# GELU of two feed-forward layers kept as two fp16 parts, in token ranges of 512, with a listed order of events

**Trace summary.** The page is one execution under the profiler, slowest core; times in us unless marked ns, Lnnn a source line. Parts: engine busy times, 40 slices in busy tenths (PEclk is TensorE's granted clock), DMA queues, the critical chain, the costliest instruction groups (busy, mean ns, idle before and its releaser), DMA issues.

```text
span 398.4 us, 6021 instructions
## 1 busy us (share of the span) xinstructions
PE 361.1 (91%) x2157; PEld 174.6 (44%) x2157; DVE 307.9 (77%) x501; ACT 248.7 (62%) x433; POOL 150.2 (38%) x169
## 2 busy tenths in 40 slices
PE   7998969999999999999999979987987898877696
PEld 3643422222222222222234438855764464555485
DVE  7459998999999999999713446867999868999643
ACT  2573227999999999999997572323640453562431
POOL 4060079990000000000000023358687758847243
PEclk9999997999999999999999999998999588996899
DMA  7867643535000000000000000000000000000001
GB/s 199 265 108 124 144 97 64 116 62 112 2 1 2 1 2 1 2 2 1 1 2 1 2 0 2 0 2 0 2 1 2 0 0 2 26 1 2 26 2 53
DMA packets 14672, 14.22 MB, mean 36 GB/s; under 512 B 5235, under 2 KB 12979, under 8 KB 14454
## 3 DMA queue, kind: packets, MB, share of 16 engines
q1 hardware_dynamic: 12214, 11.70, 13.0%
q10 hardware_dynamic: 2176, 1.64, 1.4%
q0 software_dynamic: 256, 0.52, 0.8%
HBM read 5.40 MB, written 1.06 MB: 16 GB/s over the span
## 4 chain that ended last, share of the span: by engine, by line
PE 67%; DVE 23%; ACT 6%; issue 3%; POOL 1%; ACTq 0%; POOLq 0%; DVEq 0%
PE ps L1354 16%; PE ps L1340 14%; PE ps L1317 7%; PE ps L1494 7%; DVE mx L1051 4%; DVE s_wide L1152 4%; PE ps L1269 4%; PE ps L1483 3%; DVE xn L980 3%; PE ps L1468 3%; DVE pack L1141 3%; DVE stats L963 2%; PE ps L1529 2%; PE ps L1258 2%; PE ps L1299 2%
## 5 line engine op out<-in xcount | busy, mean ns | idle before, releaser
L869 ACT ACTIVATE pbuf<-ps,exp_scale 128x512 f32<-128x512 f32 x256 | 156.4, 693 | 15.9 <-PE ps L1340 12.8
L1051 DVE TENSOR_REDUCE mx<-ps 128x1 f32<-128x1024 f32 x128 | 150.2, 1218 | 9.9 <-PE ps L1317 6.7
L1340 PE MATMUL ps<-pack 64*128 64x512 f16 x256 | 87.9, 386 | 2.1 <-ACT pbuf L869 1.4
L1354 PE MATMUL ps<-pbuf,v_slot 128*32 128x512 f32 x512 | 69.1, 611 | 2.2 <-ACT pbuf L869 1.1
L1340 PEld LDWEIGHTS ps<-pack 64*128 64x128 f16 x256 | 23.2, 94 | 87.3 <-ACT pbuf L869 63.8
L1494 PE MATMUL ps<-w_nat,pack 128*128 128x256 bf16 x384 | 53.6, 286 | 1.8 <-POOL pack L719 1.8
L731 POOL TENSOR_TENSOR pbuf<-wT 128x1024 f32<-128x1024 f32 (+3 forms) x32 | 49.9, 1573 | 11.1 <-ACT wT L920 11.1
L1317 PE MATMUL ps<-pack 64*128 64x512 f16 x128 | 48.9, 385 | 5.0 <-DVE mx L1051 4.7
L719 POOL TENSOR_TENSOR pack<-pack 128x256 bf16<-128x256 f32 x64 | 42.0, 667 | 24.8 <-DVE pack L1141 24.8
L1317 PE MATMUL ps<-parts,pack 64*128 64x512 f16 x128 | 49.9, 395 | 0.0
L1141 DVE TENSOR_TENSOR pack<-pack 128x256 f32<-128x256 f32 x64 | 35.1, 558 | 18.1 <-ACT pack L914 18.0
(11 more groups left out here) (136 smaller groups left out, 389.0 us busy)
## 6 DMA issues: line engine op xcount, KB each, us to landing
w_nat<-in_L_ffn_w_dram SPq DMA_DIRECT2D x2, 1024.0 KB, 6.9
pack<-pack SPq DMA_DIRECT2D x3, 512.0 KB, 4.9
pack<-pbuf SPq DMA_DIRECT2D x20, 64.0 KB, 2.7
x_res<-in_L_attn_a_x_dram SPq DMA_DIRECT2D x4, 256.0 KB, 3.8
pack<-parts SPq DMA_DIRECT2D x16, 64.0 KB, 2.3
pack<-parts SPq DMA_DIRECT2D x32, 32.0 KB, 2.0
out_dram<-x_res SPq DMA_DIRECT2D x4, 256.0 KB, 2.1
w_nat<-in_L_attn_b_Wqkv_dram ACTq DMA_DIRECT2D x1, 768.0 KB, 6.4
```

Of the source, the lines that this page charges most:

```text
L869: act.activation(pbuf[:, c % 2, j, :], ps[:, b, :], ACT.Exp, scale=exp_scale[:, 0:1]).then_inc(drained[b], 1)
L1051: dve.tensor_reduce(mx[:, par, k:k + 1], ps[:, b:b + 2, :].rearrange("p b k -> p (b k)"), AX_X, ALU.max) \
L1340: pe.matmul(ps[:, b, :], k_group[0:ROWS, at, j, P * c:P * c + P].rearrange("p g t -> p (g t)"), q_rows[0:ROWS, at, qh, j, :].rearrange("p ...
L1354: ins = pe.matmul(ps[32 * j:32 * j + 32, PV_BANK, :], v_slot[:, qh, c, j, :], pbuf[:, c % 2, j, :], start=(c == 0), stop=(c == TT - 1))
```

**Old kernel.**

| what | value |
|---|---|
| median of 3 runs | 401.43 us (399.44 to 403.08) |
| the profiled execution, its own time | 400.46 us |
| its span in the trace | 398.4 us |
| mean granted TensorE clock | 0.953 |
| busy share: TensorE, VectorE, ScalarE, GpSimd | 91%, 77%, 62%, 38% |

**Computes.**

```python
def _L0_ffn_ref(x, w1, b1, w2, b2):
    w1q = _bit_quant(w1)          # scale, round, clip: in value -1, 0 or 1
    w2q = _bit_quant(w2)
    h = jnp.einsum('bsd,fd->bsf', x, w1q) + b1          # 256 -> 1024 features
    h = jax.nn.gelu(h, approximate=False)
    return jnp.einsum('bsf,df->bsd', h, w2q) + b2       # 1024 -> 256 features

x = x + attn_a(_layernorm(x), ...)      # softmax over 1024 tokens, 16 heads of 16
x = x + _L0_ffn_ref(_layernorm(x), ...)
x = x + attn_b(_layernorm(x), ...)      # softmax over the 16 heads of one token, causal in the head's number
x = x + _L0_ffn_ref(_layernorm(x), ...)
```

**Change tried.** The GELU is taken in place in PSUM. ScalarE multiplies it by a power of two of its own for each feature and writes fp16 (`g_hi`); VectorE forms the scaled GELU minus this part, also fp16 (`g_lo`), reading PSUM, and with it the bank of `h` comes free. The inverse power is multiplied into the second ternary weight, which stays bf16. `y_part` has two parts in place of three, and GpSimd's `g3` is gone. Each FFN has two ranges of 512 tokens in place of four of 256. A few small VectorE instructions find the powers. The sorted slots are replaced by one written list.

```diff
-RANGES = (((0, 2), (2, 2), (4, 2), (6, 2)), ((0, 2), (2, 2), (4, 2), (6, 2)))
+RANGES = (((0, 4), (4, 4)), ((0, 4), (4, 4)))
...
-KEPT = 3
-RANGE = 256
+KEPT = 4
+RANGE = 512
...
+TAIL_ORDER = (
...
+    ('x_rest', 3, 3), ('res_pair', 1, 0), ('h', 1, 1, 0), ('res_pair', 1, 1), ('h', 1, 1, 1), ('h', 1, 1, 2), ('gelu', 1, 1, 1),
+    ('g_hi', 1, 1, 0), ('h', 1, 1, 3), ('g_hi', 1, 1, 1), ('g_lo', 1, 1, 0), ('h', 1, 1, 4), ('h', 1, 1, 5), ('gelu', 1, 1, 2),
+    ('g_lo', 1, 1, 1), ('y_part', 1, 1, 0), ('g_hi', 1, 1, 2), ('h', 1, 1, 6), ('gelu', 1, 1, 3), ('g_lo', 1, 1, 2),
+    ('h', 1, 1, 7), ('gelu', 1, 1, 4), ('g_hi', 1, 1, 3), ('gelu', 1, 1, 5), ('gelu', 1, 1, 6), ('g_lo', 1, 1, 3),
+    ('gelu', 1, 1, 7), ('g_hi', 1, 1, 4), ('g_hi', 1, 1, 5), ('g_hi', 1, 1, 6), ('g_lo', 1, 1, 4), ('g_lo', 1, 1, 5),
+    ('y_part', 1, 1, 1), ('g_hi', 1, 1, 7), ('g_lo', 1, 1, 6), ('y_part', 1, 1, 2), ('g_lo', 1, 1, 7), ('y_part', 1, 1, 3),
+    ('y_part', 1, 1, 4), ('y_part', 1, 1, 5), ('y', 1, 2), ('y', 1, 3), ('res_pair', 1, 2), ('res_pair', 1, 3),
+)
...
-            def third_gelu_part(r, s, f):
-                k = kept(r, s)
-                pool.wait_ge(g_rest, number["h", r, s, f] + 1)
-                pool.tensor_tensor(g_low[:, k, f, :], g_left[:, k, f, :], g_mid[:, k, f, :, 1], ALU.subtract) \
-                    .then_inc(g3_ready, 1)
...
-                src = is_filled(act, key)[:, 0:RANGE]
+                src = is_filled(act, key)[:, 0:P * RANGES[r][s][1]]
+                act.activation(src, src, ACT.Gelu, bias=b1_col[:, f:f + 1]).then_inc(gelu_ready, 1)
...
-                act.activation(g_full[:, kept(r, s), f, :], src, ACT.Gelu, bias=b1_col[:, f:f + 1]) \
-                    .then_inc(drain_sem(key), 1)
...
+                act.mul(g_hi[:, kept(r, s), f, 0:width], bank(("h", r, s, f))[:, 0:width], g_unit[:, f:f + 1]) \
+                    .then_inc(g_hi_ready, 1)
...
-                dve.tensor_tensor(g_left[:, k, f, :], g_full[:, k, f, :], g_top[:, k, f, :, 1], ALU.subtract).then_inc(g_rest, 1)
+            def gelu_lo(r, s, f):
+                key = ("h", r, s, f)
+                width = P * RANGES[r][s][1]
+                dve.wait_ge(g_hi_ready, number[key] + 1)
+                dve.scalar_tensor_tensor(out=g_lo[:, kept(r, s), f, 0:width], in0=bank(key)[:, 0:width],
+                                         scalar=g_unit[:, f:f + 1], in1=g_hi[:, kept(r, s), f, 0:width],
+                                         op0=ALU.mult, op1=ALU.subtract).then_inc(drain_sem(key), 1)
...
-                    for n, part in enumerate((g_top[:, k, f, v, 1], g_mid[:, k, f, v, 1], g_low[:, k, f, v])):
-                        ins = pe.matmul(out, part, w2T[:, f, :], start=False,
-                                        stop=(f == FC - 1 and n == NPART - 1 and i == 1))
+                    for n, part in enumerate((g_hi, g_lo)):
+                        ins = pe.matmul(out, part[:, k, f, v], w2T[:, f, :], start=False,
+                                        stop=(f == FC - 1 and n == 1 and i == 1))
```

More of the change, by code:

```diff
@@ L114 @@
 QUADS = H // 4
-LAST_STEP = 0.45
-LAST_LAG = (0.3, 2.7, 17.8)
-RANGES = (((0, 2), (2, 2), (4, 2), (6, 2)), ((0, 2), (2, 2), (4, 2), (6, 2)))
[L122 to L141, removed]
@@ L142 @@
-HEADS_LAG = (0.0, 2.7, 8.6, 9.89, 11.1, 11.36, 13.07, 13.77, 14.1, 15.1)
-PROD_LAG = (3.4, 5.43, 7.0, 7.6)
-SUM_LAG = 2.2
-Y_LAST = FC - 2
-KEPT = 3
-RANGE = 256
[L152 to L169, removed]
@@ L172, in output_slots @@
[L172 to L180, removed]
+RANGES = (((0, 4), (4, 4)), ((0, 4), (4, 4)))
+Y_LAST = FC - 2
+KEPT = 4
+RANGE = 512
+G_TOP = 2.0 ** 13
+G_BOUND = 256.0
@@ L183, in range_of @@
+EXPONENT = 0x7F800000
+MAGNITUDE = 0x7FFFFFFF
 def range_of(r, t):
     return next(s for s, (first, n) in enumerate(RANGES[r]) if first <= t < first + n)
[L188 to L200, removed]
@@ L203, in heads_slots @@
[L203 to L214, removed]
@@ L217, in tail_events @@
-def tail_events():
[L218 to L226, removed]
+TAIL_ORDER = (
+    ('w', 0), ('score', 3), ('score', 4), ('w', 1), ('exp', 4), ('score', 5), ('score', 6), ('exp', 5), ('w', 2), ('exp', 6),
+    ('ao_t', 0), ('pv', 0), ('div', 0), ('score', 7), ('ao_t', 1), ('exp', 7), ('exp', 8), ('score', 8), ('w', 3), ('score', 9),
+    ('score', 10), ('exp', 9), ('exp', 10), ('div', 1), ('score', 11), ('o', 'a', 0), ('pv', 1), ('ao_t', 2), ('o_out', 'a', 0),
+    ('div', 2), ('ao_t', 3), ('exp', 11), ('score', 12), ('o', 'a', 1), ('exp', 12), ('score', 13), ('div', 3), ('ao_y', 0),
+    ('exp', 13), ('o_out', 'a', 1), ('score', 14), ('score', 15), ('res', 0, 0), ('exp', 14), ('score', 16), ('pv', 2),
+    ('exp', 15), ('score', 17), ('exp', 16), ('ao_y', 1), ('exp', 17), ('score', 18), ('o', 'a', 2), ('res', 0, 1),
+    ('score', 19), ('var', 1, 0), ('o_out', 'a', 2), ('pv', 3), ('exp', 18), ('score', 20), ('o', 'a', 3), ('ao_y', 2),
+    ('o_out', 'a', 3), ('exp', 19), ('norm', 1, 0), ('exp', 20), ('score', 21), ('ao_y', 3), ('exp', 21), ('res', 0, 2),
+    ('score', 22), ('score', 23), ('res', 0, 3), ('exp', 22), ('pv', 4), ('var', 1, 1), ('exp', 23), ('score', 24),
+    ('score', 25), ('exp', 24), ('score', 26), ('lnt', 1, 0), ('exp', 25), ('score', 27), ('pv', 5), ('norm', 1, 1),
+    ('exp', 26), ('exp', 27), ('score', 28), ('lnt_out', 1, 0), ('lnt', 1, 1), ('score', 29), ('x_rest', 1, 0), ('score', 30),
+    ('lnt_out', 1, 1), ('pv', 6), ('exp', 28), ('x_rest', 1, 1), ('exp', 29), ('score', 31), ('h', 0, 0, 0), ('exp', 30),
+    ('exp', 31), ('h', 0, 0, 1), ('gelu', 0, 0, 0), ('pv', 7), ('h', 0, 0, 2), ('g_hi', 0, 0, 0), ('h', 0, 0, 3),
+    ('gelu', 0, 0, 1), ('g_lo', 0, 0, 0), ('h', 0, 0, 4), ('pv_out',), ('gelu', 0, 0, 2), ('y_part', 0, 0, 0),
+    ('gelu', 0, 0, 3), ('g_hi', 0, 0, 1), ('h', 0, 0, 5), ('g_hi', 0, 0, 2), ('g_lo', 0, 0, 1), ('gelu', 0, 0, 4),
+    ('h', 0, 0, 6), ('g_lo', 0, 0, 2), ('g_hi', 0, 0, 3), ('h', 0, 0, 7), ('g_hi', 0, 0, 4), ('g_lo', 0, 0, 3), ('ao_t', 4),
+    ('gelu', 0, 0, 5), ('y_part', 0, 0, 1), ('gelu', 0, 0, 6), ('div', 4), ('g_hi', 0, 0, 5), ('y_part', 0, 0, 2),
+    ('g_lo', 0, 0, 4), ('o', 'a', 4), ('gelu', 0, 0, 7), ('g_lo', 0, 0, 5), ('y_part', 0, 0, 3), ('g_hi', 0, 0, 6),
+    ('g_hi', 0, 0, 7), ('g_lo', 0, 0, 6), ('ao_t', 5), ('o_out', 'a', 4), ('g_lo', 0, 0, 7), ('y_part', 0, 0, 4), ('div', 5),
+    ('ao_t', 6), ('y_part', 0, 0, 5), ('div', 6), ('ao_t', 7), ('o', 'a', 5), ('y', 0, 0), ('o_out', 'a', 5), ('div', 7),
+    ('ao_y', 4), ('res_pair', 0, 0), ('var', 2, 0), ('y', 0, 1), ('o', 'a', 6), ('res', 0, 4), ('ao_y', 5), ('o_out', 'a', 6),
+    ('res_pair', 0, 1), ('norm', 2, 0), ('ao_y', 6), ('var', 2, 1), ('lnt', 2, 0), ('o', 'a', 7), ('lnt_out', 2, 0),
+    ('res', 0, 5), ('o_out', 'a', 7), ('qk', 0), ('var', 1, 2), ('norm', 2, 1), ('ao_y', 7), ('qk_out', 0), ('norm', 1, 2),
+    ('prod', 0, 3), ('lnt', 2, 1), ('lnt_out', 2, 1), ('res', 0, 6), ('res', 0, 7), ('lnt', 1, 2), ('var', 1, 3), ('qk', 1),
+    ('lnt_out', 1, 2), ('x_rest', 1, 2), ('sum', 0, 3), ('prod', 0, 2), ('qk', 2), ('qk_out', 1), ('norm', 1, 3),
+    ('prod', 0, 1), ('sum', 0, 2), ('lnt', 1, 3), ('vs', 0), ('prod', 0, 0), ('lnt_out', 1, 3), ('sum', 0, 1), ('prod', 1, 3),
+    ('exp_heads', 0), ('qk', 3), ('sum', 0, 0), ('soft', 0), ('prod', 1, 2), ('x_rest', 1, 3), ('gelu', 0, 1, 0), ('wv', 0),
+    ('h', 0, 1, 0), ('vs', 1), ('prod', 1, 1), ('sum', 1, 3), ('qk_out', 2), ('g_hi', 0, 1, 0), ('h', 0, 1, 1), ('sum', 1, 2),
+    ('prod', 1, 0), ('h', 0, 1, 2), ('gelu', 0, 1, 1), ('sum', 1, 1), ('sum', 1, 0), ('prod', 2, 3), ('h', 0, 1, 3),
+    ('qk_out', 3), ('soft', 1), ('g_hi', 0, 1, 1), ('h', 0, 1, 4), ('exp_heads', 1), ('prod', 3, 3), ('g_lo', 0, 1, 0),
+    ('gelu', 0, 1, 2), ('g_lo', 0, 1, 1), ('h', 0, 1, 5), ('wv', 1), ('y_part', 0, 1, 0), ('prod', 2, 2), ('g_hi', 0, 1, 2),
+    ('sum', 2, 3), ('y_part', 0, 1, 1), ('gelu', 0, 1, 3), ('gelu', 0, 1, 4), ('h', 0, 1, 6), ('g_lo', 0, 1, 2), ('prod', 3, 2),
+    ('g_hi', 0, 1, 3), ('h', 0, 1, 7), ('sum', 3, 3), ('gelu', 0, 1, 5), ('g_hi', 0, 1, 4), ('y_part', 0, 1, 2), ('sum', 2, 2),
+    ('prod', 2, 1), ('gelu', 0, 1, 6), ('vs', 2), ('g_hi', 0, 1, 5), ('g_lo', 0, 1, 3), ('prod', 2, 0), ('gelu', 0, 1, 7),
+    ('g_lo', 0, 1, 4), ('y_part', 0, 1, 3), ('g_hi', 0, 1, 6), ('g_lo', 0, 1, 5), ('g_hi', 0, 1, 7), ('y_part', 0, 1, 4),
+    ('sum', 3, 2), ('exp_heads', 2), ('o', 'b', 0), ('y_part', 0, 1, 5), ('g_lo', 0, 1, 6), ('prod', 3, 1), ('sum', 2, 1),
+    ('sum', 2, 0), ('prod', 3, 0), ('g_lo', 0, 1, 7), ('soft', 2), ('y', 0, 2), ('o', 'b', 1), ('y', 0, 3), ('res_pair', 0, 2),
+    ('o_out', 'b', 0), ('sum', 3, 1), ('o_out', 'b', 1), ('bo_y', 0), ('var', 2, 2), ('wv', 2), ('norm', 2, 2), ('o', 'b', 2),
+    ('vs', 3), ('res', 2, 0), ('lnt', 2, 2), ('res_pair', 0, 3), ('bo_y', 1), ('lnt_out', 2, 2), ('sum', 3, 0),
+    ('o_out', 'b', 2), ('var', 2, 3), ('qk', 4), ('soft', 3), ('qk', 5), ('qk_out', 4), ('norm', 2, 3), ('exp_heads', 3),
```

(93 more changed lines are left out.)

**After the run.** The kernel now needs 6.3% less time.

The changed kernel took 375.99 us (median of 4 runs, 375.24 to 376.79) against 401.65 us before: ratio 0.9366, 95% interval 0.9316 to 0.9416, or 25.7 us less. The profiled execution spans 375.0 us at a mean granted clock of 0.953, the same clock as before.

The account below looks back on a forecast made before the run. TensorE, busy 122.56 of the tail's 146.4 us, was taken as nearest to a bound, VectorE close behind. Its 14.0 us saving gave 387 us with other work and idle unchanged, or 16.7 us off at unchanged busy share; forecast 386, range 373 to 398.

Parts of the forecast that it names:

- the sum: In the tail, TensorE and VectorE both lose about 14 us; 14 to 16.7 us off the time, forecast 386 us.
- TensorE's term: Tail's second FFN products: 384 to 256 matmuls, 128 fewer at 0.11 us each, 14.0 us off TensorE.
- GpSimd's term: In the tail, GpSimd loses 64 times 662 ns, 42.4 us, and one hand-over from hidden layer to output.
- the larger ranges and the shorter hand-over: In the tail's FFNs, waiting for four tiles instead of two takes a little back; the shorter hand-over gives a little.
- VectorE and ScalarE: In the tail, VectorE's subtractions fall from 35.8 to 22.0 us; ScalarE's GELUs and copies rise from 30.4 to 38.2 us.
- The way to a slower end: Heads' stage: PSUM banks free late, TensorE waits 0.7 us more per 32 chunks, 22 us return, about 409 us; slower 0.09.

**Why the prediction was right in its direction and short by ten.**

The prediction took TensorE's 14 us off a tail whose order it left as it was, forecast 386 us with a range of 373 to 398, and the kernel took 376.0 us against 401.65 before: 25.7 us gained where 15.7 were forecast. The time lies inside the range, but that is partly luck. The case that the sum described, the work taken off and the order of events left alone, took 397.5 us, at the range's slow end; most of the gain came with the new order and its wide ranges, which the sum put at nothing.

**The main cause.** The gain is the work taken off together with an order in which that work sets the time; neither alone brings it. With the two parts alone, in the old order and ranges, the kernel took 397.5 us, 3.6 less than before. With the list and the wide ranges but TensorE's dropped matmuls and GpSimd's dropped subtractions put back, it took 392.0, 8.4 less. Together they gain 25.7, some 14 us more than the two summed. Two things limit this sum. The kernel with both put back keeps VectorE's smaller load, and nothing in it waits for the returned subtractions, so it is not the list alone. And it holds one stall of 5.5 us that the kernel before does not have; without that the list and the ranges would be worth some 13.7 us, an estimate, and the surplus would be some 8.

**TensorE's term** (128 matmuls, 14.0 us off the path) was the step that failed as it was put. It took a tail in which TensorE is busy for 122.56 of 146.4 us as one where TensorE's work is the time. In the kernel before, leaving out those matmuls alone gained 4.8 us. In its profile 4.2 of the 14.0 us come off the span, TensorE stands for 5.4 us more, and its busy time falls by 9.6 us only, since its other matmuls became slower: the granted clock from 233 us on fell from 0.91 to 0.87. In the changed kernel putting the matmuls back costs 9.4 us; in the profiles 3.7 before the heads' first projection, 5.2 behind the last normalisation and nothing in the heads' stage between. So even there 14.0 us of matmuls are worth 9.4. In all, from 233 us on, the change took 18.8 us off TensorE's busy time (140.07 to 121.27) and 4.6 us off the time in which it stands (25.3 to 20.7); the sum had 14.0 and nothing.

**GpSimd's term** was a step left out. The prediction named the 42.4 us that GpSimd loses, but gave them no time. Put back under the list, as instructions whose result nobody uses, they cost 7.3 us (383.3 us); in the profiles, 5.6 of 6.8 us lie in the heads' stage. Nearly all of that is one instruction. GpSimd makes the heads' products there, and the returned subtractions take turns with these; they hold up VectorE's addition of the mask, eight times in all, of which the third took 5.51 us in place of 0.21. In the kernel before, with the subtractions in their old place, the eight together took 5.5 us, in the changed kernel 7.7. So 7.3 us is the price of this load in this place of the list; that the kernel before paid it is not shown. The Trainium skill, SBUF — State Buffer, section "Who interferes with whom", states that a VectorE instruction with two inputs in SBUF contends with a GpSimd instruction that reads SBUF, and that one with a single input there, outside certain fast modes, does not. The trace agrees on both: the mask's addition has two inputs in SBUF, while the lower part reads PSUM and SBUF and took 740 to 752 ns with GpSimd's load and without.

**The list** was taken for nothing; the prediction let the larger ranges and the shorter hand-over cancel. Without the savings on TensorE and GpSimd the list and the ranges are worth 8.4 us as measured. The order matters by more than that: the wide ranges in the old order, by a fixed rule, took 413.7 us, 37.7 more than under the list with the same instructions; TensorE stood for 25.9 us more, and the same matmuls kept it busy for 13.9 us more at a granted clock of 0.82. What the list does can be seen in part at TensorE's queue, which goes through its events in order: its waits for the normalisation fell from 12.1 us to 2.8, while others grew. Moving these transposes later in the old order, and nothing else, took them from 13.4 us to 0.2 and the time from 397.5 to 391.6; TensorE then stood longer elsewhere (8.8 us for the heads' outputs in place of 5.8), in all only 2.9 us less, while its busy time fell by 4.8. So this standing is one part of what the list mends. Which of its other moves bring the rest, and how much of its worth needs the wide ranges, wasn't separated.

**VectorE and ScalarE.** The lower part took 745 ns in place of the 686 forecast, 23.8 us for 32; GELU and upper part took 676 and 713 ns in place of 597 each, 44.4 us in place of 38.2. That these cost time was not seen, and no run puts VectorE's old load back; with each of the instructions cut into two of half the width the kernel took 378.6 us, 2.6 more, which is not clear of the noise.

**The way to a slower end**, TensorE standing for banks that the lower part frees late, exists but is small: 3.0 us in four waits with the parts alone, 1.5 in one with the list, where 22 us were feared.

**What to carry to other kernels.**

A busy share of 84% does not say that the busiest engine's work is the time: leave part of that work out of the old kernel and see what comes back, here 4.8 of 14.0 us, before counting it. Look at the clock in both profiles, too: here some 4.4 of the 14.0 us went to other matmuls that became slower. Work taken off and a new order of the same events were worth more together than apart here, where each engine goes through a fixed queue, so such a change should be timed with its order drawn up anew. Before a load that was put back is called the price of that load, look for the one instruction that it holds up: 38 us on GpSimd cost 7.3 us, and one stall of 5.5 us was most of it.

**What the runs showed of the hardware.**

**VectorE's wait for GpSimd** can last longer than one GpSimd instruction. With the subtractions put back, the mask's addition, 0.22 us when nothing holds it, stood from 290.50 us until 296.0; GpSimd's timeline over this stretch (start us, us, what):

```profile
290.54 1.21 POOL L709 TENSOR_TENSOR above<-b_all 128x256 bf16<-128x256 f32 x2
291.68 1.21 POOL L709 TENSOR_TENSOR below<-b_all 128x256 bf16<-128x256 f32 x2
292.82 1.96 POOL L720 TENSOR_TENSOR pbuf<-wT 128x512 f32<-128x512 f32 x2
294.71 1.21 POOL L709 TENSOR_TENSOR above<-b_all 128x256 bf16<-128x256 f32 x2
```

The addition ended when this unbroken row of eight instructions did, at 295.9 us, and none of them is longer than about 1.3 us. The kernel with both loads back shows the same stall, 5.52 us. It is not the rule: at 352.02 us in the same run the addition took 0.39 us and ended between two of the subtractions of another unbroken row, and in the changed kernel its longest, 1.88 us, ended at 322.29 us within an unbroken row of products that went on to 323.97. What gives VectorE its turn in one row and not in the other is not shown. The same section of the Trainium skill states, for VectorE's two-port modes, that whoever issues first gets the shared pair for the whole instruction; no run here shows that for such a mode, and this addition waited once for eight instructions.

**TensorE's granted clock** fell where TensorE had stood, and the matmuls behind that paid for it. In the kernel before without its third matmuls TensorE was busy for 4.49 of the 6.80 us from 353.70 to 360.50, at a granted clock of 1.00; from there to 377.60 the clock was 0.50, the lower of its two levels (1.2 and 2.4 GHz), and TensorE was busy for 12.39 of the 17.10 us. Over all nine executions of that kernel the mean granted clock was 0.927 to 0.952, against 0.949 to 0.962 in 18 of the kernel before.
